# Five norms of a chain of four cross-attention layers: the scaling step on GpSimd instead of VectorE

## The diff under test

The branches `y1`, `y2` and `y4` leave VectorE's program and one branch enters GpSimd's, at the same place of the order. It waits for the power of its own engine (by semaphore) and writes the same tiles and raises the same semaphore.

```diff
@@ GpSimd's program
                         nc.gpsimd.tensor_tensor(rstd[:, at], var[:, at], neg_half[:, at], ALU.pow).then_inc(S["rstd_ready"], 1)
+                    elif what in SCALED:
+                        half = i if what == "y4" else h
+                        pool.wait_ge(S["rstd_ready"], count(NORMS, ("n" + what[1], h, i)))
+                        for b in range(NB):
+                            at = half * NB + b
+                            nc.gpsimd.tensor_scalar(oz[half][:, b], x_all[:, at], mv[:, at, 0:1], rstd[:, at:at + 1], ALU.subtract, ALU.mult
+                                                    ).then_inc(S["norm_ready"], 1)
@@ VectorE's program
-                    elif what in ("y1", "y2"):
-                        dve.wait_ge(S["rstd_ready"], count(NORMS, ("n" + what[1], h, 0)))
-                        for b in range(NB):
-                            at = h * NB + b
-                            nc.vector.tensor_scalar(oz[h][:, b], x_all[:, at], mv[:, at, 0:1], rstd[:, at:at + 1], ALU.subtract, ALU.mult
-                                                    ).then_inc(S["norm_ready"], 1)
@@ VectorE's program
-                    elif what == "y4":
-                        dve.wait_ge(S["rstd_ready"], count(NORMS, ("n4", h, i)))
-                        for b in range(NB):
-                            at = i * NB + b
-                            nc.vector.tensor_scalar(oz[i][:, b], x_all[:, at], mv[:, at, 0:1], rstd[:, at:at + 1], ALU.subtract, ALU.mult
-                                                    ).then_inc(S["norm_ready"], 1)
```

## What the kernel has to compute

```python
# layer 0: one head, no norm
x = x + alpha * attention(x, ctx)
# layer 1: 16 heads, then an MLP of 1024
h = norm(x) * ln1_w + ln1_b                  # "1"
x = x + attention(h, ctx) @ cproj_w + cproj_b
h = norm(x) * ln2_w + ln2_b                  # "2"
x = x + gelu(h @ fc_w + fc_b) @ proj_w + proj_b
# layer 2: 32 query heads on 8 key heads, the norm comes last
x = norm(x + attention(x, ctx) @ Wo + bo) * gamma + beta        # "3"
# layer 3: two attentions of 16 heads of 128, then an MLP of 1024
for i in (1, 2):
    h = norm(x) * ln_scale[i] + ln_offset[i]                    # "4", rounds 0 and 1
    x = x + attention_i(h, ctx) @ wo[i] + bo[i]
h = norm(x) * ln_mlp_scale + ln_mlp_offset                      # "4", round 2
return x + gelu(h @ w_fc1 + b_fc1) @ w_fc2 + b_fc2

def norm(x):                                  # over the 256 features
    return (x - mean(x)) * rsqrt(var(x) + eps)
```

## The kernel as it stood

| what | before |
|---|---|
| time, median of 3 runs | 965.36 us (962.67 to 965.52) |
| the profiled execution | 964.48 us, span 962.7 us |
| TensorE matmuls busy | 876.9 us (91%) |
| VectorE busy | 566.6 us (59%) |
| ScalarE busy | 427.5 us (44%) |
| GpSimd busy | 299.0 us (31%) |
| VectorE in the scaling, L988 and L1046 | 16 and 24 operations, median 406 and 408 ns from start to end |
| TensorE's transposes L1326 waiting for the scaling, 310 to 374 us | 3.6 us, once |
| the same, 900 to 945 us | 1.2 us, once |

### One profiled run, no edit

The page is one execution under the profiler, slowest core; times in us unless marked ns, Lnnn a source line. Parts: engine busy times, 40 slices in busy tenths (PEclk is TensorE's granted clock), DMA queues, the critical chain, the costliest instruction groups (busy, mean ns, idle before and its releaser), DMA issues.

```text
span 962.7 us, 17751 instructions
## 1 busy us (share of the span) xinstructions
PE 876.9 (91%) x6223; PEld 740.5 (77%) x6223; DVE 566.6 (59%) x1807; ACT 427.5 (44%) x1096; POOL 299.0 (31%) x344
## 2 busy tenths in 40 slices
PE   7898989989998785999999999878999999997798
PEld 5765677865555474899999999767999999997687
DVE  3576756545777754556555565564655565554464
ACT  3354732225765503554454444325455544543131
POOL 8145821106654602222212221232223322122110
PEclk9997979998998996999999999988999999999799
DMA  9300000010000100111011102301201210100001
GB/s 271 100 2 1 2 1 1 2 39 17 2 2 1 33 2 11 47 54 56 12 57 44 56 14 54 132 12 45 47 21 45 56 55 12 51 16 1 1 1 44
DMA packets 33573, 34.15 MB, mean 35 GB/s; under 512 B 3286, under 2 KB 32640, under 8 KB 33488
## 3 DMA queue, kind: packets, MB, share of 16 engines
q1 hardware_dynamic: 32144, 31.60, 11.0%
q0 software_dynamic: 1344, 1.44, 0.7%
HBM read 31.97 MB, written 1.05 MB: 34 GB/s over the span
## 4 chain that ended last, share of the span: by engine, by line
PE 68%; DVE 9%; issue 2%; ACT 2%; POOL 1%; DVEq 0%; ACTq 0%; POOLq 0%
PE bank L225 14%; PE bank L227 13%; PE bank L226 13%; PE bank L1375 6%; PE bank L1356 6%; PE bank L1271 3%; PE bank L1362 3%; PE bank L1281 2%; DVE E L834 2%; PE bank L1295 1%; PE bank L1301 1%; DVE stats L860 1%; PE bank L1404 1%; PE bank L1406 1%; PE bank L1405 1%
## 5 line engine op out<-in xcount | busy, mean ns | idle before, releaser
L663 POOL TENSOR_TENSOR E<-E,rs 128x384 f32<-128x384 f32 (+1 forms) x96 | 72.7, 757 | 364.1 <-DVE rs L1095 363.9
L771 ACT ACTIVATE E<-bank,nm 128x129 f32<-128x129 f32 x256 | 91.5, 365 | 189.0 <-DVE nm L1089 189.0
L615 POOL TENSOR_TENSOR E<-E,nm 128x512 f32<-128x512 f32 x96 | 97.8, 1042 | 86.6 <-DVE nm L834 86.5
L834 DVE CUSTOM_DVE_ANT_0 E<-bank,mask 128x128 f32<-128x128 f32 x384 | 84.9, 286 | 24.0 <-PE bank L1271 23.9
L225 PE MATMUL bank<-wo,ctxT 128*128 128x256 f32 x256 | 79.1, 309 | 5.9 <-DVE ctxT L1099 5.3
L735 ACT ACTIVATE E<-E 128x512 f32<-128x512 f32 x96 | 59.2, 630 | 49.2 <-POOL E L615 49.2
L1375 PE MATMUL bank<-PT,v 128*128 128x128 f32 x512 | 75.5, 282 | 1.6 <-ACT PT L672 1.6
L225 PE MATMUL bank<-w_v,cT 128*128 128x256 f32 x256 | 76.6, 299 | 0.3 <-issue 0.3
L1375 PEld LDWEIGHTS bank<-PT,v 128*128 128x128 f32 x512 | 70.7, 198 | 6.0 <-ACT PT L672 2.2
L1356 PE MATMUL bank<-kT,qT 128*128 128x129 f32 x512 | 75.1, 280 | 0.0
L227 PE MATMUL bank<-wo,ctxT 128*128 128x256 f32 x256 | 74.1, 289 | 0.0
(11 more groups left out here) (276 smaller groups left out, 2321.7 us busy)
## 6 DMA issues: line engine op xcount, KB each, us to landing
wst_q<-in_L_xattn_wq_dram SPq DMA_DIRECT2D x16, 256.0 KB, 3.0
wst_k<-in_L_xattn_wk_dram SPq DMA_DIRECT2D x16, 256.0 KB, 4.1
wst_v<-in_L_xattn_wv_dram SPq DMA_DIRECT2D x16, 256.0 KB, 4.3
wo_st<-in_L_xattn_wo_dram SPq DMA_DIRECT2D x16, 256.0 KB, 2.8
v_row<-in_L_xattn_bv_dram SPq DMA_DIRECT2D x16, 128.0 KB, 3.7
bias_v_row<-in_L_xattn_bias_v_dram SPq DMA_DIRECT2D x16, 128.0 KB, 4.3
oz<-in_ctx_dram SPq DMA_DIRECT2D x2, 512.0 KB, 9.1
x_all<-in_x_dram SPq DMA_DIRECT2D x2, 512.0 KB, 11.5
```

What stands on the lines that cost most here:

```text
L615: nc.gpsimd.tensor_tensor(E[:, t % SLOTS], E[:, t % SLOTS], nm[:, t % SLOTS, :, None].broadcast_to([P, 4, P]), ALU.subtract).then_inc(S["s ...
L663: nc.gpsimd.tensor_tensor(e, e, rs3[:, G % EXPS, 0:nb, None].broadcast_to([P, nb, P]), ALU.mult).then_inc(N["P_ready"], 1)
L771: last = nc.scalar.activation(E3[:, G % EXPS, b, :], Sb[G % 2][:, b * T3:(b + 1) * T3], ACT.Exp, scale=SCALE3, bias=nm3[:, G % EXPS, b:b + ...
L834: last = nc.vector.tensor_tensor_reduce(E[:, t % SLOTS, at], Sb[e][:, at * P:(at + 1) * P], masks[layer][:, h * NB + batch], -L["scale"], ...
```

## Expected

TensorE, busy 91% of the span, sets the time. Gains 1.7 + 1.3 + 0.7 + 0.5 - 0.2 = 4.0 us, cut to 3.4 us for engines slowing each other, gave 962.0 us, range 958.5 to 966.

## Measured

The edit cost 0.64% of the run time.

The changed kernel takes 971.17 us (median of 15 runs, 965.41 to 973.98) against 965.16 us before (15 runs, 962.21 to 965.76): the ratio is 1.0064, 95% interval 1.0052 to 1.0075. It is 6 us slower, where 3.4 us less were forecast. The profiled execution took 971.17 us.

A forecast was written before the change was run, and what follows sets the result against it.

The forecast's parts named there:

- The price of an operation on GpSimd: Scaling operations moved to GpSimd: some 0.4 us each expected, 1.6 us for four, against 1.38 us on VectorE.
- 364 us: Scaling at 364.41 us, where VectorE started as soon as the deviation was there: 0.2 us lost, 1.5 us at the upper bound.
- 317 us: Scaling at 317 us: perhaps 0.5 us gained, together with the place at 917 us.
- Work side by side: GpSimd and VectorE slow each other when working together, so of 4.0 us gained only 3.4 us was kept.
- 904 us: Deviation ready since about 899.6 us, VectorE scaled only at 904.24, TensorE waited 1.2 us: about 1.7 us saved.
- 627 us: Deviation ready at 626.04 us, VectorE took it at 627.64, next half's moments behind: about 1.3 us saved on VectorE's chain.
- 75 us: At 74.72 us four operations took 4.24 us on a VectorE without idle time: only 0.5 to 1 us comes back.
- The strongest way to slower: GpSimd tensor_scalar over 1 us, TensorE waits 3 us more at 364, transposes and attention subtractions late: 968 us; slower 0.10.

## Review

### Why the prediction was wrong

The main cause of the 6 us: the four scaling operations of a half take 4.84 us on GpSimd where they took 1.38 us on VectorE (5.27 and 2.06 us at 317), and at two of the ten places, the two halves of the first norm of the last layer (at 317 and 364 us), TensorE has nothing else to do in its order until the scaled tiles are there. With only these two halves on GpSimd the kernel took 971.3 us, against 964.35 us before, and its lag (how much later than in the trace before the same instruction starts) grew by 2.9 and 3.7 us at the two places and by nothing behind them. With all but these two on GpSimd it took 964.5 us.

- **The price of an operation on GpSimd: the step that failed.** The forecast put it at 0.4 us, between half of a tensor_scalar of 128x512 that took 620 ns and a tensor_tensor of 128x256 that took 731 ns. It measured 1.22 us. The row of 620 ns multiplies twice, while the change subtracts and multiplies. In a list of single operations on an idle GpSimd, 128x256 took 1.24 us with subtract and mult and 0.64 us with mult and mult, both with scalars per partition. The upper bound was none either: this tensor_scalar (1.22 us) is dearer than the tensor_tensor of the same size (0.73 us). The Trainium skill, GPSIMD Engine Reference, section "Engine selection", calls one-input work on this engine "roughly line-rate". This case's trace does not bear that out for the pair subtract and mult: 1.22 us against 0.34 us in a row on VectorE (1.38 us for four).
- **364 us, at most 1.5 us lost by the forecast, 0.2 us in its sum.** The place was read rightly as one where the scaling is the last link between moments and transposes, but at the wrong price. The last batch was scaled 1.42 us after the power before and 4.94 us after it now, 3.5 us more. The kernel fell back by 3.9 us against the trace before, by 3.4 us (the lag went from 3.2 to 6.6) against the trace in which GpSimd does the same work into a tile that nobody reads.
- **317 us, some gain expected.** The forecast named no wait of TensorE here. TensorE reached its transposes at 318.71 us and then stood at three of them for 2.6 us in all, since GpSimd delivered a batch each 1.2 us. The kernel fell back by 2.8 us. GpSimd's subtractions for the attention came behind its scaling, but they came as late when VectorE scaled and GpSimd did the same work into a tile that nobody reads, and there TensorE lost 0.1 us. The granted clock fell as well, yet not as the cause: with only the two halves at 317 and 364 us on GpSimd it was 0.76 from 324 to 334 us (1.00 before), and in that stretch the lag did not grow (2.6 to 2.4 us).
- **Work side by side.** The forecast kept back 0.6 us of its gains for GpSimd and VectorE slowing each other. With GpSimd doing the same operations at six places into a tile that nobody reads, the kernel took 965.6 us, 1.3 us more than before (0.3 to 3.4 by the interval). So contention and the delay of GpSimd's own later work together are about a fifth of the loss by the medians, at most half by the interval, and the lateness of the tiles is the rest. That the two engines do slow each other is in the trace before: four operations took 4.24 us on VectorE beside two subtractions and a weight split of GpSimd, and 1.38 us at most other places. The Trainium skill, GPSIMD Engine Reference, section "Key points", says that the engine shares its SBUF interfaces with VectorE, with contention for VectorE instructions in a two-port mode or with two SBUF inputs. The trace agrees that the two contend; which of these cases the scaling is, no run here shows.
- **904 us, 1.7 us to be gained.** The wait went and the gain did not come. The deviation was ready so early that even 4.84 us of scaling was over by 911.39 us, the transposes ran without the wait of 1.2 us that they had before, and VectorE was free. The lag to the kernel before fell from 6.8 to 6.1 us between the moments of the two halves, but in the last products of the kernel it was 6.7 us again. Nor does a fall there prove the move: with GpSimd's unread copies, and the scaling on VectorE, the lag fell by 1.2 us at this place. The granted clock from 899 to 903 us was 1.00 in that trace, 0.67 in the change and 0.57 before.
- **627 us, 1.3 us to be gained.** VectorE's next moments did come 1.2 us earlier against the lag, but the transposes of the two halves now waited for GpSimd (0.87 and 0.24 us). TensorE's lag went from 7.9 us to 7.6 us behind both halves, no more than with GpSimd's unread copies (1.3 to 0.9 us), so no gain is shown.
- **75 us, 0.5 to 1 us to be gained.** VectorE was freed of 4.24 us, GpSimd scaled until 82.7 us, and the lag did not move (+1.78 us ahead of it, +1.79 us behind).
- **The strongest way to slower, as named.** An operation over 1 us, at 364 us TensorE waiting 3 us more, subtractions held up: that is what happened. It was priced at 968 us; without the cost at 317 us it came out 3 us short.

### What to carry to other kernels

Take the price of an operation that changes its engine from a row with the same pair of arithmetic operations on that engine; a row with the same instruction name and other arithmetic was off by a factor of two at the same width here, and a wider row of it by four per column. An operation between the last reduction and a transposition belongs on the engine that does it fastest, wherever the tensor engine has nothing left to do in its order; at the other eight of the ten places the engine made no measurable difference to the time (964.5 against 964.35 us). Before one reads gains and losses off two traces, a third with the suspected part neutralised shows how far marks drift by themselves: here by 1.6 us and more, with the granted clock of the stretch as the first thing to compare.

### What the runs showed of the hardware

- GpSimd's tensor_scalar depends on its arithmetic: subtract and mult 1.24 us, subtract and subtract 1.33 us, mult and mult 0.53 to 0.64 us for 128x256; subtract and mult took 2.08 us for 128x512, so the second 256 columns cost 0.84 us.
- Constants (0.0 and 1.0) in place of scalars per partition made the same subtract and mult cheaper on both engines: 1.07 us instead of 1.22 us on GpSimd, 0.28 us instead of 0.41 us on VectorE. With them, the five norms left out and every instruction on its old engine, the kernel took 959.5 us instead of 964.0 us; whether by the price or by the values computed on is not shown. An experiment that leaves arithmetic out needs a counterpart with the same constants on the old engine.
- Between traces of equal instruction order on TensorE the granted clock of a stretch differed: from 322 to 357 us it was 1.00 (all at 2.4 GHz) before and 0.90 (part of it at 1.2 GHz) with GpSimd's unread copies. It was 0.90 there too with all but the two halves at 317 and 364 us on GpSimd, where VectorE does the scaling in this stretch. In both traces the lag to the kernel before grew by 1.6 us there.
